# Product tiles three at a time in a ring of two places, in a fused embedding, CIN and top-network kernel

**Profile.** How to read it: one execution, slowest core, us unless ns; L and a number is a source line. 1 busy time by engine, 2 the same in 40 slices (tenths; PEclk the granted TensorE clock), 3 DMA queues, 4 the chain that set the end, 5 groups by cost and what they waited for, 6 DMA issues and landing times.

```text
span 1244.6 us, 15726 instructions
## 1 busy us (share of the span) xinstructions
PE 1173.0 (94%) x6144; PEld 595.0 (48%) x6144; DVE 1100.1 (88%) x534; ACT 265.1 (21%) x420; POOL 966.7 (78%) x721
## 2 busy tenths in 40 slices
PE   0189999999999999999999999999999999999998
PEld 0023346364554636455463645546364554636454
DVE  0199999998999999899999989999998999999993
ACT  0021222222222122222212222221222222122211
POOL 7777888888788887888888887887878888644430
PEclk9999999999999999999999999999999999999999
DMA  3587677765667776566677656677765666766410
GB/s 91 150 261 236 196 225 224 211 201 155 198 197 215 223 194 205 165 202 192 219 223 204 203 159 195 194 220 223 204 205 145 205 195 221 221 194 212 120 35 1
DMA packets 116554, 234.49 MB, mean 188 GB/s; under 512 B 20768, under 2 KB 46384, under 8 KB 116480
## 3 DMA queue, kind: packets, MB, share of 16 engines
q1 hardware_dynamic: 100064, 229.26, 56.8%
q0 software_dynamic: 16384, 4.23, 5.4%
q10 hardware_dynamic: 32, 0.01, 0.0%
HBM read 157.91 MB, written 8.40 MB: 134 GB/s over the span
## 4 chain that ended last, share of the span: by engine, by line
PE 87%; POOL 5%; DVE 3%; issue 2%; DMA 2%; SPq 1%; ACT 0%; ACTq 0%; POOLq 0%; DVEq 0%
PE acc L528 76%; DVE zv L408 3%; POOL emb_even L331 3%; PE top_ps L587 3%; POOL emb_odd L331 2%; PE top_ps L568 2%; PE top_ps L558 2%; PE top_ps L577 1%; PE top_ps L579 1%; DMA x_rep<-x_sb 1%; PE top_ps L594 1%; PE pt L523 1%; DMA emb_odd<-tbl,idx_odd 0%; SPq L238 0%; DMA x_rows<-x0t_odd 0%
## 5 line engine op out<-in xcount | busy, mean ns | idle before, releaser
L408 DVE TENSOR_TENSOR zv<-x_ps,rot 128x2048 f32<-128x2048 f32 (+1 forms) x533 | 1099.6, 2120 | 112.8 <-PE acc L528 61.3
L528 PE MATMUL acc<-zv,w_sb 128*64 128x512 f32 x3296 | 776.7, 594 | 3.6 <-DVE zv L408 3.4
L344 POOL TENSOR_TENSOR zp<-rot,x_rep 128x1024 f32<-128x1024 f32 x200 | 475.6, 2381 | 112.2 <-DMA x_rep<-x_sb 100.7
L528 PEld LDWEIGHTS acc<-zv,w_sb 128*64 128x64 f32 x3296 | 321.8, 137 | 362.2 <-issue 229.3
L331 POOL DMA_INDIRECT emb_even<-tbl,idx_even x256 | 244.8, 956 | 66.7 <-issue 63.7
L331 POOL DMA_INDIRECT emb_odd<-tbl,idx_odd x256 | 245.0, 957 | 65.0 <-issue 63.2
L439 ACT ACTIVATE x_ps<-x_rep 128x1024 f32<-128x1024 f32 x128 | 132.2, 1033 | 500.0 <-DVE zv L408 334.5
L528 PE MATMUL acc<-zp,w_sb 128*64 128x512 f32 x800 | 221.9, 592 | 2.0 <-POOL zp L344 2.0
L528 PE MATMUL acc<-zv,w 128*64 128x512 f32 x640 | 156.8, 607 | 16.9 <-DVE zv L408 16.9
L528 PEld LDWEIGHTS acc<-zp,w_sb 128*64 128x64 f32 x800 | 84.6, 137 | 89.5 <-issue 52.4
L445 ACT ACTIVATE x_sb<-acc 128x512 f32<-128x512 f32 x96 | 57.4, 597 | 294.8 <-PE acc L528 294.1
(11 more groups left out here) (33 smaller groups left out, 155.2 us busy)
## 6 DMA issues: line engine op xcount, KB each, us to landing
rot<-x_rows SPq DMA_DIRECT2D x256, 512.0 KB, 9.2
x_rep<-x_sb SPq DMA_DIRECT2D x256, 256.0 KB, 4.9
quad<-x_rows SPq DMA_DIRECT2D x32, 512.0 KB, 5.3
emb_even<-tbl,idx_even POOLq DMA_INDIRECT x256, 2.3
emb_odd<-tbl,idx_odd POOLq DMA_INDIRECT x256
x_rows<-x0t_odd SPq DMA_DIRECT2D x16, 256.0 KB
x_rows<-x0t_even SPq DMA_DIRECT2D x14, 256.0 KB, 4.7
w_sb<-w SPq DMA_DIRECT2D x2, 512.0 KB, 5.0
```

The lines of the kernel that those rows point to most:

```text
L344: nc.gpsimd.tensor_tensor(out=zp[:, n % POOL_RING, :], in0=rot[s % SETS][:, j, :], in1=x_rep[layer - 1][:, g, :], op=ALU.mult).then_inc(zp ...
L408: nc.vector.tensor_tensor(out=zv[:, n % RING, 0:tiles, :], in0=bass.AP(x_ps[unit % 2], 0, [[STEP, P], [0, tiles], [1, STEP]]), in1=rot[s % ...
L528: ins = nc.tensor.matmul(acc[bank][HID * ab:HID * ab + HID, :], weights, z[:, ab * BANK:(ab + 1) * BANK], start=first, stop=last)
```

**Timings so far.**

- time, median of 3 runs: 1247.42 us (1247.13 to 1248.85)
- profiled execution, its own time: 1246.43 us
- its span in the profile: 1244.6 us
- TensorE matmul busy: 1173.0 us (94%), 6144 instructions
- VectorE busy: 1100.1 us (88%), 534 instructions
- GpSimd busy: 966.7 us (78%)
- ScalarE busy: 265.1 us (21%)
- chain that ended last: 87% TensorE, 5% GpSimd, 3% VectorE
- mean granted TensorE clock: 0.999

**Reference program.**

```
e = stack([tbl_f[ids[:, f]] for f in 0..31], axis=1)           # (2048, 32, 16)
x0 = xk = e
for W in (W0, W1, W2):                                          # W0 (32,32,64), W1 and W2 (32,64,64)
    xk = relu(einsum('bmd,bhd,mhk->bkd', x0, xk, W))
    outs.append(sum(xk, axis=2))
h = concat(outs + [dense_ctx], axis=1)                          # (2048, 208)
h = maximum(h @ W_top1 + b_top1, 0)                             # 512
h = maximum(h @ W_top2 + b_top2, 0)                             # 256
y = h @ W_top3
```

**Patch.** VectorE's tiles of a unit are grouped 3 and 2 in layer 0, and 3, 3 and (where GpSimd makes only one tile or none) 1 or 2 in layers 1 and 2; before it was 2, 2, 1 and 2, 2, 2 and the rest. The ring has two places of three tiles, six tiles in all as before. TensorE takes all GpSimd tiles of a unit after the next-to-last VectorE operation, not one after each of two.

```diff
-RING, POOL_RING = 3, 4
+RING, POOL_RING = 2, 4
...
 def vec_ops(layer, s, g):
-    ops = [(0, 2), (2, 2), (4, 1 if layer == 0 else 2)]
+    if layer == 0:
+        return [(0, 3), (3, 2)]
+    ops = [(0, 3), (3, 3)]
     pooled = len(pool_tiles(layer, s, g))
-    if layer > 0 and pooled < 2:
+    if pooled < 2:
         ops.append((6, 2 - pooled))
     return ops
...
-        zv = sb("zv", [P, RING, 2, STEP])
+        zv = sb("zv", [P, RING, 3, STEP])
...
                 for i in range(ops - 1):
                     vec_tiles(layer, s, g, i)
-                    if i >= 2 - pooled and pooled > 0 and i - 2 + pooled < pooled:
-                        pool_tile(layer, s, g, i - 2 + pooled)
                     if (layer, s, g, i) == (1, 0, 1, 1):
                         transpose(1)
+                for i in range(pooled):
+                    pool_tile(layer, s, g, i)
```

**Outcome.** Slower: a run takes 12.1% more time than it did.

| | before | after |
|---|---|---|
| time, median | 1248.13 us (1247.13 to 1249.56) | 1398.45 us (1397.23 to 1400.75) |
| ratio | | 1.1206, 95% interval 1.1185 to 1.1226 |
| profiled execution: time, span | 1246.43, 1244.6 us | 1397.56, 1395.7 us |
| VectorE busy | 1100.1 us, 534 instructions | 1092.0 us, 374 instructions |
| VectorE waiting for TensorE | 61.3 us in 102 waits | 222.5 us in 160 waits |

A forecast was written before the change was run, and what follows sets the result against it. The prediction took TensorE to bound the middle of the run, with two places making it stall: 11.5 us more a block, some 15 blocks, 170 us less a few early. It expected 1412 us, range 1350 to 1450, slower at 0.93.

The forecast's parts named there:

- TensorE sets the time in the middle, so VectorE's cheaper instructions buy nothing: Mid-run, TensorE is busy throughout from 600 to 800 us, so 24 us less VectorE work lies off the path.
- The tile cost: VectorE products: a tile adds 1.066 us, so an instruction of three tiles should take 3.35 us.
- The 0.15 us saved per instruction: VectorE: each instruction costs 0.15 us of its own; instructions fall from 533 to about 373, 24 us less work.
- In a unit of seven VectorE tiles TensorE stalls 1.5 us before the second three and 2.3 us before the next unit's first: Units grouped 3, 3, 1: with two places TensorE waits 1.5 and 2.3 us; top-network matmuls hide part in some units.
- Layer 0 adds 1.7 and 0.5 us a block: Layer 0, with VectorE tiles grouped 3 and 2: further stalls of 1.7 and 0.5 us.
- Units of six VectorE tiles with two of GpSimd's between them just keep up: Units with six VectorE tiles and two GpSimd tiles between them: TensorE just finds its tiles ready.
- 0.5 us from TensorE's last slot to VectorE's start, and 0.2 us back: Hand-overs: 0.5 us from the last slot to a VectorE product, read from a trace; 0.2 us product to matmul, estimated.
- 83.3 us a block against 71.8, 11.5 more: One block of 128 rows, stepped through: 83.3 us after the change against 71.8 before, 11.5 more.
- The two lags: Delays between the engines, 0.5 us TensorE to VectorE and 0.2 us back; the range was said to come mostly from them.
- A few microseconds less at the start, where VectorE binds: Early in the run, where VectorE binds, the change was to save a few microseconds.
- Some 15 blocks, 170 us, 1412 in all: Whole run: some 15 blocks at 11.5 us more give 170 us, less a few early; 1412 us expected.
- The other side, VectorE pacing TensorE so that its savings come through (1225 us): Strongest opposite case: VectorE really paces TensorE and its 24 us come through, about 1225 us; chance of faster 0.04.

**Why the prediction was right, and which terms were off.**

The change made VectorE's instructions larger (three product tiles instead of two) and left the ring between VectorE and TensorE two places instead of three; it took the kernel from 1248.13 to 1398.45 us. The main cause of the slowdown is the number of places in the ring, not the size of the instructions. With two, a VectorE instruction may start only when the instruction two before it has been consumed, and the two engines run in one loop of 6.32 us (3.37 us to make three tiles, 2.82 us to contract them, 0.13 us of handing over) wherever TensorE has too little other work in between. Taking only the third place away from the kernel before gave 1393.12 us; giving the changed kernel a third place brought it from 1398.45 to 1253.67 us (to make room, its first top layer reads the second one's weights, so it computes other values with the same matmuls). GpSimd's tiles taken in the order of the changed kernel, with three places of two tiles kept, made no difference: 1248.90 us.

- *TensorE sets the time in the middle, so VectorE's cheaper instructions buy nothing.* Right. VectorE's busy time fell by 8.1 us (1100.1 to 1092.0) rather than the 24 forecast, and with three places of three tiles, where it fell to 1082.9, the kernel was not faster at all. The tile cost was right: 3.353 us for three against 3.35. The 0.15 us saved per instruction is partly an effect of the records: back-to-back products overlap in them (three products of three tiles take 9.89 us in the timeline, not 10.06).
- *In a unit of seven VectorE tiles TensorE stalls 1.5 us before the second three and 2.3 us before the next unit's first.* The places were right, the sizes too large: the trace shows 0.88 and 1.91 us of idle time between the matmul records, which run 0.21 us past the last slot (matmuls of a plain run start 0.215 us apart; a slot is one such step), so 1.1 and 2.1 us. As forecast, work of the top network shortens the second in some units, to 0.4 us where 16 of its matmuls stand.
- *Layer 0 adds 1.7 and 0.5 us a block.* In the trace 1.4 and 0.4 (idle times of 1.17 and 0.15 us behind its two units).
- *Units of six VectorE tiles with two of GpSimd's between them just keep up.* Right: no idle time stands ahead of their second three in the block from 602.85 to 684.57 us.
- *0.5 us from TensorE's last slot to VectorE's start, and 0.2 us back.* These terms were mis-sized; the 0.2 was an estimate with no row behind it. In the stalls VectorE starts 0.33 us after the last slot (626.24 + 12 x 0.215 = 628.82, start 629.15), and TensorE follows VectorE's end by 0.04 us (the second three of a unit) or 0.14 us (a first three). The 0.5 had been read at a tile whose four matmuls were interleaved with the last of the top network's, not at a plain run of matmuls.
- *83.3 us a block against 71.8, 11.5 more.* Measured 81.9 against 72.6, 9.3 more. The two lags account for the 2.2 us that were too many. A block has eight such waits, three with 0.37 us of lag and five with 0.47, where 0.7 had been put: 2.1 us. The waits of one block add up to 9.0 us in slots. The base of 71.8, added up from slots, was 0.8 too low too, but it stands in both blocks and drops out of the difference.
- *A few microseconds less at the start, where VectorE binds.* Wrong in sign. The first transposes of an even block after the start came 10.4 us later (159.4 against 149.0); with three places of three tiles they still came 6.2 us later, and with two places of two tiles 7.5, so the missing place costs there as well. For the 6.2 us two reasons show in the trace, and their shares stay open: a product of three tiles waits for one more transfer while the transfers are only just arriving (the first product starts 1.5 us later), and the transposes of the second block stand behind six tiles of their unit instead of four and came 5.4 us later (93.1 against 87.7), with the transfers of that block behind them.
- *Some 15 blocks, 170 us, 1412 in all.* Measured 1398.45 us: 14 below. Fifteen was right: behind that mark the span grew by 140.7 us, 15.1 blocks of 9.3. The block term was too large by 2.2 us a block, some 30 us in all; that only 14 of them show is luck, since the start, which was to give a few microseconds back, cost 10.4.
- *The other side, VectorE pacing TensorE so that its savings come through (1225 us).* Not seen. With three places of three tiles, where the savings are kept and the waits are gone, the time was 1253.67 us.

Same storage, different places: two places of three tiles and three places of two both hold six tiles, and differ by 150 us; two places of two hold four and take 1393.12 us. A place that is filled with one tile is taken as a whole: giving the third instruction of a unit a small place of its own (eight tiles of storage in all) brought 1398.45 down to 1335.64 us, 62.8 less. It did not bring back the rest, for the other two instructions still share two places.

**What to carry to other kernels.**

In a ring between two engines that are both nearly busy, count places, not bytes: with k places, making one item plus the two hand-overs must fit into the time in which the consumer works through the k-1 items behind it, and this has to be checked at the shortest stretch of the order (here a single tile and a GpSimd tile), not on the average. Here making three tiles takes 3.37 us and the hand-overs 0.23; with two places TensorE has 1.72 us of work behind the item there, with three 4.30 (the same and the next three tiles, five at 0.86). Two and three places were run, more were not. Making instructions larger at constant storage takes places away, and the fixed cost that it saved here was worth nothing while the other engine was the one at its limit. When both engines of a pair turn out idle for a tenth of the time at a full clock, look in the chain of waits for the two alternating.

**What was not expected of the hardware.**

- The hand-over is cheap and regular in this trace: 0.09 us from the end of the matmul records (which is modelled) to VectorE's start, and 0.04 or 0.14 us from VectorE's end to the matmul. Of the loop of 6.32 us 6.19 are the work of the two engines.
- TensorE's busy time grew from 1173.0 to 1199.2 us with the same 6144 matmuls, while its idle time grew as well. Busy time is the union of overlapping records, and where matmuls stand apart each stretch adds its tail (12 matmuls that start 0.215 us apart show as 2.79 us, not 2.58), so 86% busy hid that a block took 13% longer; the count of matmuls in a window (949 against 1064 in 200 us) is the better measure.
